# Eight rounds written out in a row, with semaphores that count through the program

## The edit

There is one set of semaphores. Each round knows how far every semaphore was counted before it and adds that to the constants of its waits. Nothing is cleared, so the reports, the clearing, the waits at the ends of rounds and the raising after the first round are gone. All rounds are written out one after the other on each engine, without a loop.

```diff
 class Round:
-    def __init__(self, plan, now, was=None, before=None):
-        self.plan, self.now, self.was, self.before = plan, now, was, before
+    def __init__(self, plan, sems, earlier=None):
+        self.plan, self.sems = plan, sems
+        self.before = earlier.plan if earlier else None
+        self.base = dict.fromkeys(sems, 0)
+        if earlier:
+            for name in sems:
+                self.base[name] = earlier.base[name] + self.before.totals().get(name, 0)
...
     def count(self, name, n):
-        if n > 0:
-            return self.now[name], n
-        return self.was[name], self.before.totals()[name] + n
+        return self.sems[name], self.base[name] + n
...
-        sets = [{name: sem(f"s_{name}_{i}") for name in round_sems} for i in range(2)]
-        s_arrive = sem("s_arrive")
-        go = {e: sem(f"s_go_{e}") for e in ("pe", "act", "dve", "sp")}
+        sems = {name: sem(f"s_{name}") for name in round_sems}
...
-            eng.wait_ge(r.now["hhi"], order + 1)
+            eng.wait_ge(*r.count("hhi", order + 1))
...
-        FIRST = Round(Plan(prev=False, own=True, front=True), sets[0], sets[1], front_only)
-        MIDDLE = [Round(middle, sets[b], sets[1 - b], middle) for b in range(2)]
-        LAST = Round(last, sets[1], sets[0], middle)
+        ROUNDS = [Round(Plan(prev=False, own=True, front=True), sems, SETUP)]
+        for _ in range(B - 2):
+            ROUNDS.append(Round(middle, sems, ROUNDS[-1]))
+        ROUNDS.append(Round(last, sems, ROUNDS[-1]))
...
-                    if r.was and s == ARRIVE:
-                        arrive(pe)
-                if r.was:
-                    let_go(pe, "pe")
...
             a_round(SETUP)
-            a_round(FIRST)
-            with pe.Fori(0, (B - 2) // 2):
-                a_round(MIDDLE[1])
-                a_round(MIDDLE[0])
-            a_round(LAST)
+            for r in ROUNDS:
+                a_round(r)
             a_round(REST)
...
-            def clear(semaphores, reached):
-                pool.wait_ge(s_arrive, 4)
-                for name, value in reached.items():
-                    pool.wait_ge(semaphores[name], value)
-                for name in reached:
-                    pool.sem_clear(semaphores[name])
-                pool.sem_clear(s_arrive)
-                for s in go.values():
-                    pool.sem_inc(s, 1)
...
-                    if r.was and s == CLEAR:
-                        clear(r.was, r.before.totals())
```

More of the change, by code:

```diff
@@ L196 @@
 class Round:
-    def __init__(self, plan, now, was=None, before=None):
-        self.plan, self.now, self.was, self.before = plan, now, was, before
+    def __init__(self, plan, sems, earlier=None):
[5 more added lines that the diff above has]
+                self.base[name] = earlier.base[name] + self.before.totals().get(name, 0)
     def known(self, name, n):
-        return n > 0 or self.was is not None and name in self.before.totals()
+        return n > 0 or self.before is not None and name in self.before.totals()
     def count(self, name, n):
-        if n > 0:
-            return self.now[name], n
-        return self.was[name], self.before.totals()[name] + n
-    def of(self, i):
-        return self.now if i >= 0 else self.was
+        return self.sems[name], self.base[name] + n
 def buffer(u):
@@ L381, in h_lo @@
         def h_lo(eng, r, order):
-            eng.wait_ge(r.now["hhi"], order + 1)
+            eng.wait_ge(*r.count("hhi", order + 1))
             eng.tensor_tensor(h16[:, 1, :, :], h32[:, :, :], h16[:, 0, :, :],
-                              ALU.subtract).then_inc(r.now["hlo"], 1)
+                              ALU.subtract).then_inc(r.sems["hlo"], 1)
         def qk_lo(eng, r, n, which):
-            eng.wait_ge(r.now["qkhi"], 2 * n + which + 1)
+            eng.wait_ge(*r.count("qkhi", 2 * n + which + 1))
             eng.tensor_tensor(qk16[:, which, 1, :, :], qk32[:, :, :], qk16[:, which, 0, :, :],
-                              ALU.subtract).then_inc(r.now["qklo"], 1)
+                              ALU.subtract).then_inc(r.sems["qklo"], 1)
         def o_lo(eng, r, k):
@@ L471, in load_x @@
                              x_t[bass.ds(batch, 1), :, 2 * n:2 * n + 2, :].rearrange("b p t c -> p (b t) c")
-                             ).then_inc(r.now[("x0", "x1")[i % 2]], 16)
+                             ).then_inc(r.sems[("x0", "x1")[i % 2]], 16)
             def turn_h(r, order):
-                sp.wait_ge(r.now["hhi"], order + 1)
-                sp.wait_ge(r.now["hlo"], order + 1)
+                sp.wait_ge(*r.count("hhi", order + 1))
+                sp.wait_ge(*r.count("hlo", order + 1))
                 if order >= 2:
-                    sp.wait_ge(r.now["side"], r.plan.last_reader(r.plan.norms[order - 2]))
-                elif r.was:
+                    sp.wait_ge(*r.count("side", r.plan.last_reader(r.plan.norms[order - 2])))
+                elif r.before:
                     read = r.before.last_reader(r.before.norms[order - 2])
@@ L570, in a_round @@
                     if r is SETUP and s == FRONT_ALONE[1][3] + 2:
-                        sp.wait_ge(r.now["qkept"], 32)
-                        sp.wait_ge(r.now["kkept"], 32)
+                        sp.wait_ge(*r.count("qkept", 32))
+                        sp.wait_ge(*r.count("kkept", 32))
                         for rows in range(4):
-                            load_qk(r, 0, r.now["qk0"], rows, slice(0, N // 2))
+                            load_qk(r, 0, r.sems["qk0"], rows, slice(0, N // 2))
                     for i in r.plan.piece_at(s, "a", 2):
@@ L577, in a_round @@
                             store(r, i // 2, b)
-                    if r.was and s == ARRIVE:
-                        arrive(sp)
                 if r is SETUP:
-                    sp.wait_ge(r.now["qkept"], 64)
-                    sp.wait_ge(r.now["kkept"], 64)
+                    sp.wait_ge(*r.count("qkept", 64))
+                    sp.wait_ge(*r.count("kkept", 64))
                     for rows in range(4):
-                        load_qk(r, 0, r.now["qk0"], rows, slice(N // 2, N))
-                if r.was:
-                    let_go(sp, "sp")
+                        load_qk(r, 0, r.sems["qk0"], rows, slice(N // 2, N))
             sp.dma_start(ident32[:, :], ident).then_inc(s_ident, 16)
@@ L598, in _ @@
             a_round(SETUP, -1)
[L599 to L603, removed]
+            for b, r in enumerate(ROUNDS):
+                a_round(r, b)
             a_round(REST, B)
@@ L624, in scores @@
                 if u == 8:
-                    pe.wait_ge(r.now["qk1"], 16 * QK_DMAS)
+                    pe.wait_ge(*r.count("qk1", 16 * QK_DMAS))
                 h = GH * g + hh
@@ L630, in scores @@
                                    k_op[:, h, 512 * c:512 * c + 512], start=True, stop=True)
-                mm.then_inc(r.now["scores"], 1)
+                mm.then_inc(r.sems["scores"], 1)
             def transposes(r, u):
@@ L651, in times_v @@
                     if k in (0, 1):
-                        pe.wait_ge(r.now[("vop0", "vop1")[g]], 16)
+                        pe.wait_ge(*r.count(("vop0", "vop1")[g], 16))
                 if tiles[-1] >= KT:
@@ L656, in times_v @@
                     if k in (0, 1):
-                        pe.wait_ge(r.now[("vhop0", "vhop1")[g]], 16)
+                        pe.wait_ge(*r.count(("vhop0", "vhop1")[g], 16))
                 for t in tiles:
@@ L671, in times_v @@
                 if tiles[-1] == NT - 1:
-                    mm.then_inc(r.of(k)["pv"], 1)
+                    mm.then_inc(r.sems["pv"], 1)
             def turn_inverse(r, k):
@@ L686, in bank_read @@
                 if at == 0:
-                    if r.was:
+                    if r.before:
                         pe.wait_ge(*r.count("v32" if r.before.front else "m32", 0))
@@ L691, in bank_read @@
                 if before in "qk":
-                    pe.wait_ge(r.now["qk32"], 2 * i + (2 if before == "k" else 1))
+                    pe.wait_ge(*r.count("qk32", 2 * i + (2 if before == "k" else 1)))
                 elif before == "v":
-                    pe.wait_ge(r.now["v32"], i + 1)
+                    pe.wait_ge(*r.count("v32", i + 1))
                 elif before == "o":
-                    pe.wait_ge(r.now["x1done"], r.plan.tails.index(i) + 1)
+                    pe.wait_ge(*r.count("x1done", r.plan.tails.index(i) + 1))
                 elif before == "m":
-                    pe.wait_ge(r.now["m32"], r.plan.messages(i))
+                    pe.wait_ge(*r.count("m32", r.plan.messages(i)))
                 else:
-                    pe.wait_ge(r.now["sum32"], i + 1)
+                    pe.wait_ge(*r.count("sum32", i + 1))
             def q_or_k(r, n, which):
@@ L708, in q_or_k @@
                 if which == 0:
-                    pe.wait_ge(r.now["ht"], 16 * (r.plan.norms.index(("front", n)) + 1))
```

(51 more changed lines are left out.)

185 lines of the change are left out of this document (85 added, 100 removed).

## The computation

```python
h = relu(layernorm(x))
q, k, v = heads(h @ Wq.T + bq), heads(h @ Wk.T + bk), heads(h @ Wv.T + bv)
s = where(adj == 0, -inf, q @ k.T / sqrt(32))
x = x + merge(softmax(s) @ v) @ Wo.T + bo
h = relu(layernorm(x))
mi, mj = h @ Wi.T, h @ Wj.T
x = x + adj.sum(1)[:, None] * (mi + b) + adj @ mj
```

## Where the time went without the edit

| what | before |
|---|---|
| median of 3 runs | 1470.85 us (1464.4 to 1473.36) |
| the profiled execution's own time | 1470.2 us |
| its span | 1468.4 us |
| instructions in the trace | 34691 |
| TensorE busy (matmuls) | 1287.6 us (88%) |
| VectorE busy | 1190.0 us (81%) |
| ScalarE busy | 1087.7 us (74%) |
| GpSimd busy | 912.7 us (62%) |
| granted TensorE clock, mean | 0.963 |
| chain that ended last | TensorE 44%, GpSimd 16%, VectorE 14%, issue 12%, DMA 7% |

### Its profile

The page is one execution under the profiler, slowest core; times in us unless marked ns, Lnnn a source line. Parts: engine busy times, 40 slices in busy tenths (PEclk is TensorE's granted clock), DMA queues, the critical chain, the costliest instruction groups (busy, mean ns, idle before and its releaser), DMA issues.

```text
span 1468.4 us, 34691 instructions
## 1 busy us (share of the span) xinstructions
PE 1287.6 (88%) x11840; PEld 873.5 (59%) x11840; DVE 1190.0 (81%) x2836; ACT 1087.7 (74%) x2034; POOL 912.7 (62%) x1333
## 2 busy tenths in 40 slices
PE   3478997999889997889989998799998999889985
PEld 2345664567556674557756675456755577555654
DVE  5379897978888887788889788598889888887872
ACT  4278886878778886678868778587877788787862
POOL 1245585855857666676768658386586767674561
PEclk9889999999999999999999999799999999999998
DMA  6685569554885449855596547955488554943341
GB/s 220 170 153 110 100 126 181 115 113 91 171 160 106 106 105 160 156 94 110 109 208 126 110 90 151 154 112 114 94 172 175 94 116 102 204 95 66 71 83 44
DMA packets 459682, 184.89 MB, mean 126 GB/s; under 512 B 360416, under 2 KB 442848, under 8 KB 459488
## 3 DMA queue, kind: packets, MB, share of 16 engines
q1 hardware_dynamic: 459488, 182.49, 62.3%
HBM read 64.95 MB, written 33.55 MB: 67 GB/s over the span
## 4 chain that ended last, share of the span: by engine, by line
PE 44%; POOL 16%; DVE 14%; issue 12%; DMA 7%; POOLq 2%; SPq 2%; ACT 2%; DVEq 0%; another core or an unknown queue 0%; ACTq 0%
PE t_ps L640 11%; PE s_ps L629 8%; PE o_ps L662 7%; POOL probs L1167 6%; PE side_ps L766 6%; DVE probs L979 4%; PE side_ps L715 4%; DMA h_t<-h 3%; DVE probs L995 2%; PE side_ps L741 2%; DMA k_op<-qk_next 2%; DVE probs_t L986 2%; PE o_ps L668 2%; DVE stats L1017 1%; POOLq L1207 1%
## 5 line engine op out<-in xcount | busy, mean ns | idle before, releaser
L979 DVE CUSTOM_DVE_ANT_0 probs<-s_ps,mask_add 128x1024 f32<-128x1024 f32 x512 | 625.4, 1221 | 181.9 <-PE s_ps L629 122.2
L828 ACT ACTIVATE probs<-probs,neg_max 128x1024 f32<-128x1024 f32 x512 | 590.4, 1153 | 191.0 <-DVE neg_max L979 188.8
L1167 POOL TENSOR_TENSOR probs<-probs 128x256 f16<-128x256 f32 x512 | 359.1, 702 | 410.1 <-DVE probs L995 366.3
L640 PE MATMUL t_ps<-ident,probs 128*128 128x128 f32 x3072 | 445.8, 279 | 49.7 <-DVE probs_t L986 30.1
L640 PEld LDWEIGHTS t_ps<-ident,probs 128*128 128x128 f32 x3072 | 366.5, 143 | 195.1 <-issue 62.9
L834 ACT COPY probs_t<-t_ps 128x512 f32<-128x512 f32 x512 | 296.6, 579 | 96.8 <-PE t_ps L640 82.3
L629 PE MATMUL s_ps<-k_op,q_op 128*128 128x512 f16 x1024 | 315.0, 390 | 43.0 <-DMA k_op<-qk_next 30.1
L986 DVE COPY probs_t<-t_ps 128x256 f32<-128x256 f32 x512 | 211.5, 413 | 1.4 <-PE t_ps L640 1.1
L662 PE MATMUL o_ps<-probs_t,v_op 128*32 128x256 f32 x3072 | 207.0, 387 | 4.2 <-DVE o L1007 3.5
L995 DVE CAST probs<-probs 128x256 f16<-128x256 f32 x512 | 190.5, 372 | 3.8 <-DMA probs_t<-probs 3.7
L629 PEld LDWEIGHTS s_ps<-k_op,q_op 128*128 128x128 f16 x1024 | 86.7, 99 | 138.4 <-issue 61.5
(11 more groups left out here) (78 smaller groups left out, 1317.2 us busy)
## 6 DMA issues: line engine op xcount, KB each, us to landing
x_in<-in_x SPq DMA_DIRECT2D x64, 256.0 KB, 3.1
qk_next<-qk SPq DMA_DIRECT2D x64, 256.0 KB, 2.6
q_op<-qk_next SPq DMA_DIRECT2D x60, 256.0 KB, 5.1
k_op<-qk_next SPq DMA_DIRECT2D x60, 256.0 KB, 5.7
probs_t<-probs SPq DMA_TRANSPOSE x512, 2.5
out<-base SPq DMA_DIRECT2D x32, 256.0 KB, 2.4
v_next<-m SPq DMA_DIRECT2D x24, 256.0 KB, 2.9
v_op<-v_next SPq DMA_DIRECT2D x16, 384.0 KB, 4.9
```

The source lines that it names most:

```text
L640: mm = pe.transpose(t_ps[:, half, P * j:P * j + P], probs[:, buffer(u), P * k:P * k + P], ident32[:, :])
L828: nc.scalar.activation(at, at, ACT.Exp, bias=neg_max[:, u:u + 1], scale=-1.0, accum_out=row_sum[:, u:u + 1]).then_inc(r.now["exp"], 1)
L979: nc.vector.tensor_tensor_reduce(out=probs[:, buffer(u), :], in0=s_ps[:, u % 2, :], in1=mask_add[:, 2 * qb + qt, :], scale=-1.0, scalar=3e ...
L1167: nc.gpsimd.tensor_tensor(probs16[:, u % 4, 1, :], probs[:, buffer(u), KT * P:N], probs16[:, u % 4, 0, :], ALU.subtract).then_inc(r.of(u)[ ...
```

## Forecast, written ahead of the run

TensorE was taken to set the pace; two jumps back (19.1 us) and eight clearings (18.4 us) sum to 37.5 us off 1470.85, giving 1433 us, range 1416 to 1451.

## Timing with the edit

New time over old: 0.9689, so faster.

The changed kernel takes 1424.22 us (median of 4 runs, 1422.32 to 1427.46) against 1471.55 us before: a ratio of 0.9689, with a 95% interval of 0.9652 to 0.9727, so 3.1% faster. The profiled execution took 1427.46 us with a span of 1425.7 us; that of before had 1468.4 us. The profiled pair therefore shows 42.7 us of the 47 us between the medians.

What follows compares the result with a forecast made beforehand.

Steps and rivals of the forecast that it cites:

- TensorE sets the pace, and a wait elsewhere counts only as far as it reaches it: In a stretch of one round TensorE is busy 157.57 of 168.90 us, so what it loses there is lost to the end.
- Eight clearings at 2.3 us, 18.4 us: GpSimd's clearing, once followed through VectorE's 3.9 us wait to TensorE's 2.3 us; eight times that, 18.4 us, comes off.
- the eight waits of the forecast: GpSimd's eight waits in the clearing, 43.8 us together; in the one followed GpSimd is held for 6.1 us.
- Two jumps at 9.57 us, 19.1 us: Loop's two jumps back: a stretch with one takes 178.47 us against 168.90, 9.57 more; two make 19.1 us off.
- TensorE's own gap: Before a score product TensorE waits only for its own instructions exactly twice, 12.4 us together, so both jumps show.
- Nothing is added to the path; a long straight program is fed in time: Waits and increments keep their number; unlikely slower case, 6.8 us issue gap in eight rounds, 1487 us; over 1% slower: 0.04.

Runs made afterwards that it cites:

- the written-out kernel: Kernel before with all rounds written out instead of looped on all five engines, the clearing and two semaphore sets kept: 1452.95 us, ratio 0.9894.

## Review

### Why the prediction was right, and where its terms were off

The forecast was 1433 us, within 1416 to 1451, and the kernel takes 1424.2 us instead of 1471.6. The cause of the gain is that GpSimd no longer stands still for about 7.5 us per round to clear semaphores, and that the engines no longer jump back twice. In the profiled pair the clearings are 27.4 us of the 42.7 us gained and the two seams with a jump 17.7 us (a seam is the passage from one round to the next); the other seams take 2.5 us back. With the loop undone and the clearing kept the kernel took 1453.0 us; with the clearing cut in 13 parts and the loop kept, 1446.1; with both, and the last clearing left out, 1428.8; the kernel before took 1467.4 to 1467.7 beside them.

- **TensorE sets the pace, and a wait elsewhere counts only as far as it reaches it.** Right. With the clears kept but cut in 13 parts, GpSimd still waited 33.7 us in them; VectorE's wait for GpSimd was then 5.0 us in all, and the kernel took 1446.1 us instead of 1467.7. Idle clears put into the changed kernel, in a row that holds GpSimd for 4 us once in each round, cost nothing within any round; rows that hold it for 12 us cost 8.2 to 10.6 us each.
- **Eight clearings at 2.3 us, 18.4 us.** The mechanism was right, the size too small: it measured 27.4 us. Three things were missed. The wait of 2.3 us in which TensorE waited for VectorE is not all that a clearing costs; rounds in which TensorE's clock stayed full lost 2.6 to 2.9 us. In three of seven clearings TensorE was granted 0.88 of its full clock in the 14 us around its stall, and these lost 3.9 to 4.4 us. And the last clearing has nothing behind it that could absorb it: GpSimd's last addition waits 5.7 us for it, and leaving that one out gained 4 us (0.3%). It is a ninth, which the eight waits of the forecast do not hold; the first of those eight, in the first round, was 1.45 us long and cost nothing.
- **Two jumps at 9.57 us, 19.1 us.** Nearly right: 17.7 us at the two seams in the trace, and about 15 us for the loop written out with nothing else changed (1453.0 us against 1467.7). That 9.57 came so near is in part luck: it is the difference of one pair of rounds, and seams without a jump scatter by up to 4 us either way. And the reason given was only part of it. The forecast named TensorE's own gap as what shows the jump. At the first jump that gap was 6.75 us, but it stands largely where TensorE would wait for the next round's keys anyway (3.5 and 4.8 us at the same seams of the changed kernel). With the loop on TensorE alone the two seams lost 1.6 and 2.5 us, with the loop on SyncE alone 4.3 and 5.4 us, with all five loops 8.3 and 9.5 us. SyncE, held 6.8 us behind its jump when all engines jump, asks for the next x late, and the first q product waits 6.3 us instead of 2.5 us for its h, the normalized x. Comparing a whole round with a jump against one without had all of it in it, so the size came out right in spite of the reason. What the jumps of the other three engines cost by themselves no run shows.
- **Nothing is added to the path; a long straight program is fed in time.** Right for the seams of the changed kernel: no gap on "issue" ahead of a score product is left in its trace. The Trainium skill, page "Runtime: NRT & Kernel Launch", section "Instruction fetch mechanics", says that fetching ahead is sequential and mostly hidden, and that a taken branch out of the pages at hand stalls until its target is fetched. The traces agree: gaps of 6.75 and 5.65 us on TensorE behind the two jumps, ten instruction packets in the 12 us around the first of them where the written-out kernel has one, and no such gap when the loop tells the engine ahead of time where it jumps to.
- **The reports, the waits for release and the second set of semaphores.** The forecast gave them no price, and they have hardly one. Written out, with the clears in parts and the last one gone, the kernel that still has all of them took 1428.8 us, a ratio of 0.974 to the kernel before where the changed kernel has 0.969; the intervals overlap.

What stays open: why the loop that names its target ahead gains nothing in total (1467.6 us). It was 10 us ahead of the kernel before by round 5 and lost 8 us again, most of it behind the end of the loop, where VectorE and ScalarE had gaps of 2.8 and 1.8 us on "issue"; what the engines fetched there the trace does not tell. Open too is why, in that kernel, x landed late although SyncE was no longer held.

### What to carry to other kernels

Work of the instruction queue alone, such as waits and clears in a row, on an engine that looks idle by its busy share cost nothing here as long as it was shorter than what was buffered behind it (4 us), and cost about its excess, and more where TensorE's clock fell, beyond that (7.5 and 12 us): cut it into pieces, or count semaphores up instead of clearing them, and keep it away from the last operation of the program. Price a loop's jump by whole rounds with and without it, by more than one pair, and look at the engine that issues the transfers too, since its gap comes back a few steps later as a late load. When a wait at a seam is taken away, look for the next one in line before counting the gain: loading the next round's keys a step ahead took 19.6 us off one wait and put 12.2 us on another, and the kernel got no faster (1429.5 us).

### What the runs showed of the hardware

- A semaphore clear on GpSimd takes 44 ns and the next follows after 71 to 73 ns; a clearing of 61 semaphores with its waits held GpSimd's queue for some 7.5 us (648.0 to 655.5 us in one round). By estimate the work behind covers 4.4 to 4.9 us of a hold: 7.5 us held lost 2.6 to 2.9 us where the clock stayed full, and 11.9 us (165 clears in a row) lost 7.2 to 7.5 us in the eight steps around its start, in the middle rounds, ahead of most of the loss that comes with the lower clock; 4 us (55 clears) lost nothing.
- A jump back over two rounds, taken by all five engines, stopped TensorE for 5.65 and 6.75 us; SyncE asked for its next transfer 6.8 us behind the last one at the first jump, and 4.0 us behind it where SyncE alone had a loop. With the target named ahead, TensorE's gap was gone and SyncE's was 0.84 us, at no gain in time.
- A stall of TensorE can cost more than its length: clearings after which the granted clock was 0.88 over 14 us lost 1.0 to 1.8 us more than those with 1.00, and gaps of 2.25 and 2.27 us had the one and the other.
